# A fused cross-attention, batch-axis attention and mixture-of-experts kernel: the sum kept in place, the second normalisation shared between two engines, and the clock-keeping products moved

### Which function is being tuned?

```python
x = x + xattn(layernorm(x), ctx_1024, ctx_1024, mask)     # x 4x512x256, context 4x1024x256, 16 heads of 16
# the second block, on h = x (the sequence axis of its attention is the axis of length 4)
ln1 = layernorm(h, ln1_weight, ln1_bias)
q, k, v = split(ln1 @ qkv_weight.T)                       # 16 query heads, 4 key/value heads
scores = where(causal, einsum("sbhd,tbhd->bhst", q, k) * scale, least)
attn = einsum("bhst,tbhd->sbhd", softmax(scores), v)
h2 = h + attn @ proj_weight.T
ln2 = layernorm(h2, ln2_weight, ln2_bias)
gate = softmax(ln2 @ router_weight.T)                     # 8 experts, the 2 best of each token
out = h2 + sum over the two best e of gate_e * (gelu(ln2 @ w1[e]) @ w2[e])
```

### What was edited?

- The sum h of a step is written over x in the tile `xt`, so that each step has its own place; x_out has a semaphore for each step, "keep" waits for the copy of its own step's x to the output, and no longer for "res" or "n2" of step j-2. Two of these copies are issued earlier.
- The lists have four buffers instead of two, and the waits for the scatter of step j-2 are gone.
- "n2" does half of the normalised rows on ScalarE (two instructions instead of four); a new item "n2d" does the other half on VectorE. "T2" turns the first half when "n2" is done, and the second when "n2d" is.
- The table load behind a square root is put behind the n2, twin and first full2 items that follow it directly.
- The scheduler gets a "favour" added to the urgency of each kind of item, and a slack of 0.2 instead of 0.6.
- The products of the identity: 4 and 8 instead of 12 and 16 at two places ahead of the second block; new ones, 22 ahead of T2 of the last step and 3 ahead of the router of the last step.

```diff
@@ -117,7 +117,7 @@
     return order, index, before, steps, after
 
 
-SEAM = {GROUPS: 4, GROUPS + 1: 7, GROUPS + 2: 12, GROUPS + 3: 16}
+SEAM = {GROUPS: 4, GROUPS + 1: 7, GROUPS + 2: 4, GROUPS + 3: 8}
 FILL = 684
 FILL_AT = range(5, 62)
 
@@ -1020,8 +1020,9 @@
     work = {"firstd": ("DVE", 0.75), "moments": ("DVE", 1.8), "root": ("ACT", 0.25), "again": ("DVE", 0.8), "rates": ("DVE", 0.8), "first": ("ACT", 2.1), "T": ("PE", 0.5), "yout": ("ACT", 0.75),
             "qkv": ("PE", 1.5), "qkvout": ("ACT", 0.5), "score": ("DVE", 0.0, 1.45, 2.0, 2.5), "top": ("DVE", 0.95), "exps": ("ACT", 0.4), "shares": ("DVE", 1.45), "v0": ("ACT", 0.45),
             "mix": ("DVE", 0.0, 0.75, 1.0, 1.25), "ao": ("PE", 0.5, 1.0, 1.5, 2.0), "aout": ("ACT", 0.6), "keep": ("ACT", 2.1), "proj": ("PE", 1.0), "hadd": ("DVE", 0.75), "res": ("POOL", 1.4),
-            "stats": ("DVE", 1.2, 1.5), "rn": ("DVE", 0.45), "n2": ("ACT", 2.1), "twin": ("ACT", 1.05), "ids": ("DVE", 0.2), "T2": ("PE", 0.5), "full2": ("ACT", 0.8), "router": ("PE", 1.3),
+            "stats": ("DVE", 1.2, 1.5), "rn": ("DVE", 0.45), "n2": ("ACT", 1.1), "n2d": ("DVE", 0.75), "twin": ("ACT", 1.05), "ids": ("DVE", 0.2), "T2": ("PE", 0.5), "full2": ("ACT", 0.8), "router": ("PE", 1.3),
             "gates": ("DVE", 2.75), "rexp": ("ACT", 0.25), "rank": ("PE", 0.8), "place": ("DVE", 1.8), "scatter": ("POOL", 10.3)}
+    favour = {"ao": 3, "router": 3, "T2": -8, "T": 5, "moments": -8, "shares": 20, "gates": 5, "full2": 12, "twin": -8, "rexp": -12, "rn": -5, "n2d": 5, "stats": -8, "firstd": 3, "place": -8, "res": 8, "v0": 12, "score": -8, "keep": 20, "exps": -12, "rank": -5, "hadd": -5, "qkv": 3, "rates": 20, "first": 12, "qkvout": -8, "proj": 3, "root": -20, "n2": -8}
     tables = {"root": "root", "exps": "exp", "rexp": "exp"}
 
     needs = {("firstd", 0): [], ("moments", 0): [], ("root", 0, 0): [("moments", 0)], ("again", 0): [("root", 0, 0)], ("root", 0, 1): [("again", 0)], ("rates", 0): [("root", 0, 1)]}
@@ -1031,12 +1032,12 @@
 
     for j in range(QT):
         add(("first", j), ("rates", 0 if j > 0 else -1), ("T", j - 1, KC - 1))
-        add(("keep", j), ("rates", 0 if j > 0 else -1), ("res", j - 2), ("n2", j - 2), ("qkvout", j, B - 1))
+        add(("keep", j), ("rates", 0 if j > 0 else -1), ("qkvout", j, B - 1))
         for k in range(KC):
             add(("T", j, k), ("first", j), ("firstd", j if j == 0 else -1), ("yout", j - 1, k) if j < 2 else ("yout", j, 0) if k else ("yout", j - 1, KC - 1))
             add(("yout", j, k), ("T", j, k), ("qkv", j - 2, B - 1))
             add(("aout", j, k), ("ao", j, B - 1), ("proj", j - 2, B - 1))
-            add(("T2", j, k), ("n2", j), (("yout", j, 1) if j == QT - 1 else ("full2", j, 0)) if k else ("full2", j - 1, KC - 1) if j > 0 else ("yout", 1, 1))
+            add(("T2", j, k), ("n2", j), ("n2d", j), (("yout", j, 1) if j == QT - 1 else ("full2", j, 0)) if k else ("full2", j - 1, KC - 1) if j > 0 else ("yout", 1, 1))
             add(("full2", j, k), ("T2", j, k), ("router", j - 1))
         for s in range(B):
             add(("qkv", j, s), ("yout", j, KC - 1), ("qkvout", j - (s < 2), (s + 2) % B))
@@ -1055,10 +1056,11 @@
         add(("shares", j), ("exps", j))
         add(("res", j), ("hadd", j, 1))
         add(("root", j, 2), ("stats", j, 1))
-        add(("rn", j), ("root", j, 2), ("n2", j - 1))
-        add(("n2", j), ("rn", j), ("scatter", j - 2))
-        add(("twin", j), ("n2", j))
-        add(("ids", j), ("rn", j), ("scatter", j - 2))
+        add(("rn", j), ("root", j, 2), ("n2", j - 1), ("n2d", j - 1))
+        add(("n2", j), ("rn", j))
+        add(("n2d", j), ("rn", j))
+        add(("twin", j), ("n2", j), ("n2d", j))
+        add(("ids", j), ("rn", j))
         add(("router", j), ("full2", j, KC - 1), ("place", j - 1))
         add(("gates", j), ("router", j), ("place", j - 1))
         add(("rexp", j), ("gates", j))
@@ -1080,7 +1082,7 @@
         return {"scatter": 2.4, "res": 2.6}.get(n[0], 0.25) if work[i[0]][0] != "POOL" else 0.1
 
     def urgency(i):
-        return to_end[i] - 6 * i[1]
+        return to_end[i] - 6 * i[1] + favour.get(i[0], 0)
 
     to_end = {}
     while len(to_end) < len(needs):
@@ -1102,7 +1104,7 @@
             free[engine] = ended[item] = began[item] + cost_of(item)
         return began
 
-    began = listed(0.6)
+    began = listed(0.2)
     return sorted(needs, key=lambda i: began[i])
 
 
@@ -1131,9 +1133,8 @@
     stats = sb("stats2", [P, B, 6])
     mv = sb("mv2", [P, B, 2])
     varc, std, rstd, shift = (sb(n, [P, B]) for n in ("varc2", "std2", "rstd2", "shift2c"))
-    hs = [sb(f"h{i}", [P, B, D]) for i in range(2)]
     norm = sb("norm", [P, B, D])
-    lists = [sb(f"lists{i}", [P, 2, B, WIDE]) for i in range(2)]
+    lists = [sb(f"lists{i}", [P, 2, B, WIDE]) for i in range(QT)]
     full2 = sb("full2", [P, KC, 512])
     yT = [half[:, E_ - 2, :, :].bitcast(F32) for half in (w1_hi, w1_lo)]
     aT = [half[:, E_ - 1, :, :].bitcast(F32) for half in (w1_hi, w1_lo)]
@@ -1163,19 +1164,22 @@
     proj_bank = narrow[2]
     router_bank, rank_bank, total_bank = values[:, 0:B * E_], values[:, B * E_:2 * B * E_], values[:, 2 * B * E_:2 * B * E_ + E_]
     xv = xt[:, :, :].rearrange("p (s t) d -> p s t d", s=B)
+    hs = [xv[:, :, j, :] for j in range(QT)]
 
 
     pe_done, act_done, dve_done = sem("pe_done2"), sem("act_done2"), sem("dve_done2")
     dve_step = sem("dve_step2")
     first_in, const_in, router_in, small_in = sem("lncol_in"), sem("const_in2"), sem("router_in"), [sem("wqkv_in"), sem("wproj_in")]
-    expert_in, x_out = sem("expert_in"), sem("x_out")
+    expert_in, x_out = sem("expert_in"), [sem(f"x_out{j}") for j in range(QT)]
     sum_out = [sem(f"sum_out{j}") for j in range(QT)]
     scattered = [sem(f"scattered{j}") for j in range(QT)]
     table_set = sem("table_set")
 
+    LOAD_BEHIND = [("n2", j) for j in range(QT)] + [("twin", j) for j in range(QT)] + [("full2", j, 0) for j in range(QT)]
+
     ON_PE = ("T", "qkv", "ao", "proj", "T2", "router", "rank")
     ON_ACT = ("root", "first", "yout", "qkvout", "exps", "v0", "aout", "keep", "n2", "twin", "full2", "rexp")
-    ON_DVE = ("moments", "again", "rates", "score", "top", "shares", "mix", "hadd", "stats", "rn", "gates", "place", "ids", "firstd")
+    ON_DVE = ("moments", "again", "rates", "score", "top", "shares", "mix", "hadd", "stats", "rn", "gates", "place", "ids", "firstd", "n2d")
 
     def counted(kinds):
         n, out = 0, {}
@@ -1225,16 +1229,17 @@
                     sp.dma_start(dst[:, e, :, :].rearrange("p k n -> p (k n)").bitcast(F32), split_dram[("w1", "w2")[i]][e][n]).then_inc(expert_in, 16)
 
         sp.dma_start(lncol[:, :, :], io["lncol"]).then_inc(first_in, 16)
+        sum_rows = out.rearrange("(s t p) d -> t p s d", s=B, p=P)
         for i, (name, dst) in enumerate((("wqkv", qkvw), ("wproj", projw))):
             sp.dma_start(dst, io[name].rearrange("(k p) n -> p k n", p=P)).then_inc(small_in[i], 16)
+            sp.dma_start(sum_rows[i], xv[:, :, i, :]).then_inc(x_out[i], 16)
         for tile, name in ((iota, "iota"), (base[0], "region"), (below.bitcast(mybir.dt.uint16), "below"), (every.bitcast(mybir.dt.uint16), "every"), (steps39, "steps39"), (lane, "lane"), (turns, "turns")):
             sp.dma_start(tile[:, :], io[name]).then_inc(const_in, 16)
         sp.dma_start(tokid[:, :, :, :], io["tokid"]).then_inc(const_in, 16)
         sp.dma_start(upto[:, :, :], io["upto"]).then_inc(const_in, 16)
         sp.dma_start(router[:, :, :], io["router"].rearrange("(k p) n -> p k n", p=P)).then_inc(router_in, 16)
-        sum_rows = out.rearrange("(s t p) d -> t p s d", s=B, p=P)
-        for j in range(QT):
-            sp.dma_start(sum_rows[j], xv[:, :, j, :]).then_inc(x_out, 16)
+        for j in range(2, QT):
+            sp.dma_start(sum_rows[j], xv[:, :, j, :]).then_inc(x_out[j], 16)
         for e in range(E_ - 2):
             load_expert(e)
         sp.wait_ge(*by_pe("proj", QT - 1, B - 1))
@@ -1258,8 +1263,8 @@
                 j = item[1]
                 pool.wait_ge(*by_dve("hadd", j, 0))
                 pool.wait_ge(*by_dve("hadd", j, 1))
-                pool.wait_ge(x_out, 16 * QT)
-                pool.dma_start(sum_rows[j], hs[j % 2][:, :, :], accum_op=ALU.add).then_inc(sum_out[j], 16)
+                pool.wait_ge(x_out[j], 16)
+                pool.dma_start(sum_rows[j], hs[j][:, :, :], accum_op=ALU.add).then_inc(sum_out[j], 16)
             elif item[0] == "scatter":
                 j = item[1]
                 pool.wait_ge(*by_dve("place", j))
@@ -1267,7 +1272,7 @@
                 for i in range(2):
                     for s in range(B):
                         pool.indirect_dma_start(list_dram, bass.IndirectOffsetOnAxis(rows_to[:, j, i, s:s + 1], 0),
-                                                lists[j % 2][:, i, s, :].bitcast(U32), None).then_inc(scattered[j], 16)
```

(55 more changed lines are left out.)

### What did one profiled run look like?

One profiled execution on the slowest core, in us unless ns is written; L12 is line 12 of the kernel. 1 busy time (PEld: TensorE's weight loads), 2 busy tenths in 40 slices (PEclk: granted clock), 3 DMA queues, 4 the chain that ended last, 5 costly groups with the idle time before them and its releaser, 6 DMA issues. The chain is left out here.

```text
span 826.0 us, 13232 instructions
## 1 busy us (share of the span) xinstructions
PE 703.4 (85%) x4300; PEld 428.1 (52%) x4300; DVE 555.9 (67%) x916; ACT 492.6 (60%) x952; POOL 356.5 (43%) x262
## 2 busy tenths in 40 slices
PE   3356889999899999899989999989756489999996
PEld 2242334443444434344334333667546488999996
DVE  4949777778777777788987873368554435555563
ACT  2010577778667776577775778577444316677763
POOL 4964606176025382054569960000234432544434
PEclk9675799999999999999999999999777789999999
DMA  9575273868557482207868850099223745633321
GB/s 259 204 226 156 78 250 125 241 191 271 160 177 219 125 277 98 80 2 211 254 230 278 272 215 1 3 307 392 91 65 77 257 106 134 137 34 40 37 32 20
DMA packets 59718, 130.71 MB, mean 158 GB/s; under 512 B 8868, under 2 KB 26308, under 8 KB 58196
## 3 DMA queue, kind: packets, MB, share of 16 engines
q1 hardware_dynamic: 33364, 72.86, 27.2%
q0 software_dynamic: 16848, 35.95, 16.9%
q10 hardware_dynamic: 9440, 21.06, 8.5%
HBM read 80.80 MB, written 69.39 MB: 182 GB/s over the span
## 5 line engine op out<-in xcount | busy, mean ns | idle before, releaser
L757 DVE TENSOR_REDUCE mx<-wide 128x2 f32<-128x1024 f32 x256 | 305.2, 1222 | 83.5 <-PE wide L928 82.5
L616 ACT ACTIVATE probs<-narrow 128x512 f32<-128x512 f32 x488 | 267.1, 601 | 88.1 <-PE narrow L966 86.2
L966 PE MATMUL narrow<-qst,kst 51*128 51x512 f32 x488 | 179.8, 457 | 3.5 <-ACT probs L616 3.4
L928 PE MATMUL wide<-kst,qst 49*128 49x512 f32 x512 | 157.6, 470 | 20.5 <-DMA kst<-k_pieces 8.9
L966 PEld LDWEIGHTS narrow<-qst,kst 51*128 51x128 f32 x488 | 77.6, 187 | 143.8 <-ACT probs L616 95.4
L981 PE MATMUL values<-probs,vaug 128*17 128x512 f32 x1024 | 137.0, 608 | 1.4 <-ACT probs L616 0.8
L1721 POOL DMA_INDIRECT out<-res,token x39 | 60.7, 1557 | 90.1 <-DMA out<-res,token 64.8
L928 PEld LDWEIGHTS wide<-kst,qst 49*128 49x128 f32 x512 | 67.0, 195 | 42.1 <-DVE mx L757 25.9
L462 POOL TENSOR_TENSOR turn_b<-turn_a,tab 128x1024 f32<-128x1024 f32 x10 | 24.2, 2423 | 111.6 <-ACT turn_a L610 111.0
L1269 POOL DMA_INDIRECT list_rows<-lists,rows_to x32 | 33.4, 1044 | 65.0 <-DVE rows_to L1521 56.5
L1746 ACT ACTIVATE h_hi<-narrow 128x512 fp32r<-128x512 f32 x39 | 23.3, 598 | 41.4 <-PE narrow L1826 41.4
(11 more groups left out here) (280 smaller groups left out, 1335.0 us busy)
## 6 DMA issues: line engine op xcount, KB each, us to landing
list_rows<-in_w ACTq DMA_DIRECT2D x56, 342.0 KB, 5.0
kst<-k_pieces SPq DMA_DIRECT2D x14, 784.0 KB
k_pieces<-turn_a SPq DMA_DIRECT2D x16, 512.0 KB, 5.2
w_hi<-w_hi SPq DMA_DIRECT2D x16, 512.0 KB, 12.1
w_lo<-w_lo SPq DMA_DIRECT2D x16, 512.0 KB, 12.9
turn_a<-in_w POOLq DMA_DIRECT2D x11, 512.0 KB, 6.3
w_hi<-turn_b POOLq DMA_DIRECT2D x11, 512.0 KB, 3.0
w_lo<-turn_a POOLq DMA_DIRECT2D x11, 512.0 KB, 4.7
```

The source lines that it names most:

```text
L616: nc.scalar.activation(probs[:, n % NP, :], score_bank(n), ACT.Exp, scale=DK ** -0.5).then_inc(exp_done, 1)
L757: last = nc.vector.tensor_reduce(mx[quad % 2][:, qt, :, hp, kh], slot[:, :, :], axis=AX.X, op=ALU.max)
L928: last = nc.tensor.matmul(slot[:, i, :], qst[u % 3][r:r + R_MAX, h, P * qt:P * qt + P], kst[u % 3][r:r + R_MAX, h, 512 * kh:512 * kh + 512 ...
L966: nc.tensor.matmul(score_bank(n), kst[u % 3][r:r + R_ALL, h, P * kt:P * kt + P], qst[u % 3][r:r + R_ALL, h, :], start=True, stop=True).the ...
```

### How long did it take before?

| what | value |
|---|---|
| median of three runs | 832.9 us (832.36 to 833.14) |
| the profiled execution | 827.76 us, its span 826.0 us |
| busy: PE, DVE, ACT, POOL | 85%, 67%, 60%, 43% of the span |
| mean granted TensorE clock of the span | 0.932 |

### Did it help?

Run time went down by 2.9%.

The changed kernel takes 808.1 us (median of four runs, 805.3 to 810.3) against 832.6 us for the kernel before beside it (826.4 to 833.1). The ratio is 0.9714, with a 95% interval of 0.9675 to 0.9752: 23.8 us less, 20.6 to 27.1 by the interval. The forecast was 819 us, in a range of 811 to 829 us.

The account below looks back on a forecast made before the run. The second block was taken as bound by a chain through all engines, none full, twice through a DMA. Gains 8.7 + 2 + 4.8 - 1.5 = 14.0 us, so 832.9 - 14.0 = 818.9 us, predicted as 819 us, range 811 to 829 us.

Parts of the forecast that it names:

- The waits on the DMA: Second block: with h in place, ScalarE's two waits for the add of h go, 8.7 us gained.
- 2 us behind them: Second block: 2 us more gained because the router's inputs no longer queue behind "keep".
- the new priorities: Second block: reordered items make VectorE and TensorE wait elsewhere; with clock loss about 836 us; chance of slower 0.08.
- The last step: Last step of the second block: table load, normalisation, router and transposes together gain 4.8 us.
- a table load of 1.28 us: Last step of the second block: this load leaves the chain, 1.28 us gained.
- half of a normalisation of 1.98 us: Last step of the second block: the normalisation is halved, about 1.0 us gained.
- 25 dummy products: Last step: run while TensorE waits; router from 3.60 to 1.97 us, 1.6 us gained, transposes about 0.9 us.
- The small parts: Second block: 4.8 us gained, all in the last step, less 1.5 us for added VectorE work.
- VectorE's added work: Second block: four times some 0.8 us added, of which 1.5 us counted on the path as a loss.
- The seam: Ahead of the second block: fewer dummies let TensorE start at half clock, a few us lost; chance of slower 0.08.

### Why was the prediction wrong: the new order had no term in the sum and is worth 10 us?

The direction was right, the gain lies in the second block as was said, and the time came out 11 us below the forecast of 819 us and below its range: 808.1 us. The forecast summed 14.0 us of gain; the measured one is 23.8 us (20.6 to 27.1), and by the traces, from the last attention turn to the end, 20.4 us.

**The main cause of the measured gain** is that the second block's items run in another order, which the free places allow, so that VectorE, with the same work, is left idle for less of it. Half of the gain comes from the parts in the old order, and half from the order. With all parts of the change but the items in the old scheduler's order, the kernel was 13.6 us faster than before (10.8 us by the trace); with the new order too, 23.8 us (20.4 by the trace). The order alone is thus worth 10.2 us by the ratios (some 5 to 15, an estimate from their two intervals) and 9.6 us by the traces. From the block's start to the last list of rows VectorE was busy 75.0 us of 126.6 in the kernel before, 77.8 of 115.7 with all parts in the old order, and 78.1 of 104.6 in the changed kernel: its idle time went from 51.6 to 37.9 to 26.6 us, and TensorE's from 38.5 to 24.0 to 17.2 us. TensorE's granted clock rose too, in the second 40 us of the block from 0.78 to 0.83 to 0.91, and how much of the ten us came by the clock wasn't separated. The new order ends the last projection 84.4 us after the block's start, for 101.9 with the old order, as the attention of steps 2 and 3 no longer stands behind the routing of steps 0 and 1; the last two lists of rows are ready 5.7 and 11.2 us sooner than in the old order.

**The places and the order belong together.** In the changed kernel ScalarE writes the h of step 2 at 571.8 us and normalises that of step 0 at 583.2. With two buffers of h the first would wait for the second, which stands behind it in the same engine's order, so this order could not run at all; that follows from the program and was not tried. What a scheduler makes of the freedom is not settled by freeing it: with free places and every other part, but in the order that the scheduler gives without the added favours, the kernel was only 7.5 us faster than before.

**The waits on the DMA: 8.7 us and 2 us behind them, right for this part taken alone.** The forecast took ScalarE's 8.7 us of waits for the add of h, and 2 us more because the router's inputs no longer queue behind them. With nothing but free places the kernel was 9.0 us faster (5.3 to 12.7), and 9.6 us by the trace. The 10.7 us is inside that interval. On top of the small parts, though, free places in the old order moved the ratio by nothing (0.9833 and 0.9837) and the trace by 2.8 us, so this term can't simply be added to the others.

**The step that failed: the new order stood in the sum with nothing, and in the text only as a danger.** The forecast named the new priorities only as the way to a slower kernel, by which waits would turn up elsewhere. That way exists: the plain order of the scheduler is 16.3 us slower than the change. But the forecast had already seen VectorE idle for 33.1 us behind the router, in four waits, and counted of it only what lay behind ScalarE's DMA wait. With all parts in the old order that wait was 15.5 us, in the change 11.8. So the forecast took the idle time of the engines as fixed by what depends on what, where a good part was fixed by the order of the items: a term of nothing for what measured 10.2 us (9.6 by the traces).

The Trainium skill, Perfetto Trace Analysis, section Roofline, says that a kernel whose matmul and HBM utilization are both low is bound by latency, that is by stalls and dependencies. The trace agrees for this block by busy times, which are not the same as those utilizations, in that no engine was full: between 575.1 and 615.1 us of the kernel before TensorE was busy 24.3 us of 40, VectorE 23.1, and the DMA engines for 0.37 of the time.

**The last step: 4.8 us expected, and something else happened.** Three things were named: a table load of 1.28 us, half of a normalisation of 1.98 us, and 25 dummy products that "run while TensorE waits" and bring the router from 3.6 us to 1.97. From the last addition of h to the last list the kernel before took 16.8 us (644.99 to 661.75), all parts in the old order 13.7 us (638.50 to 652.22): 3.1 us gained, not 4.8. Measured from one list to the next, even that is gone: the last list followed the one before it by 17.7 us before, and by 17.5 us with the small parts alone and 17.3 us with all parts in the old order. In the changed kernel the last list followed the one before it by 11.9 us, but the stretch from the last addition of h took 19.7 us (620.85 to 640.55), longer than before, since the dummies ran past the moment when the rows were ready (627.6 us) and held the turn back to 633.0. They did not run in waiting time. It cost nothing because another limit had come up: GpSimd's queue. Its 24 scatters (indirect DMAs of the listed rows) of steps 1, 2 and 3 ran one behind the other from 620.0 to 650.9 us, 1.27 us each, and the last eight waited only 0.88 us for their list. Without the 25 dummies the list was ready 3.4 us sooner, and the kernel took the same time (808.7 us).

The Trainium skill, DMA: Bandwidth & Descriptors, section SWDGE vs HWDGE vs iDMA, says that a DMA which adds at its destination can only come from GpSimd. The trace agrees in so far as the four adds of h stand in GpSimd's queue, with the 32 scatters; no run tried them from another engine. In the changed kernel the add of step 3 stands behind the last scatter (650.88 us). SyncE waited for it, and GpSimd was the last engine to finish the block: its queue drained from 641.4 to 658.4 us (16.95 us), TensorE's to 657.3, and the first listed rows came into use at 658.6. SyncE's wait, and the last lines of GpSimd's and TensorE's queues:

```profile
SPq L1256 <- DMA out<-xt: 1.3, 1, 1.3
...
L1910 POOLq DRAIN  x1: 16948/16948/16948, 641.4 to 641.4; - x1
...
L1910 PEldq DRAIN  x1: 2173/2173/2173, 655.1 to 655.1; - x1
```

In the kernel before the add of step 3 went out at 654.4 us, ahead of the last scatters; GpSimd's queue had drained at 675.1 us, TensorE's at 676.9. So about 1 us of the block's 122.6 (658.4 - 657.3) is new, behind GpSimd's queue. The expert stage's own 1.1 us more (149.7 for 148.6) wasn't traced to a cause.

**The small parts: priced at 3.3 us, the second term that was mis-sized.** The forecast counted 4.8 us for them, all in the last step, and took off 1.5 us for VectorE's added work. VectorE has 3.1 us more of it; no run took it out alone. With the two buffers and the old order kept, and only the small parts changed (n2 in halves, later table loads, the seam, the dummies), the kernel was 13.9 us faster (10.2 to 17.5), and 8.0 us by the trace. By the trace they act in the earlier steps: of the 7.5 us by which the last list of rows was ready sooner, 7.3 us had been won by the list ahead of it, VectorE's wait for the router fell from 33.1 to 20.6 us, and three of the four routers ran in 2.25 us or less, where in the kernel before three of four took 3.58 us or more. The forecast counted these parts in none of these steps. That its 14.0 us come near the 13.6 us of all parts in the old order is luck: 10.7 us stood for 9.0 and 3.3 us for 13.9, and together the two come to 13.6.

**The seam** (the shorter row of dummies ahead of the block) was named as a risk to the clock. With the seam cut alone the block began 1.8 us sooner and the kernel was 3.4 us faster (0.6 to 6.2), though its one trace shows 1.5 of the 1.8 us lost again inside the block, where 12 products 16 us from its start took 5.81 us for 4.14. In the changed kernel the first turns of the block did run at half clock (1.54 us for eight, 1.06 before), yet VectorE's first score came 8.7 us after the block's start, for 8.9 before.

**What stays open.** The small parts alone (n2 in halves, table loads, seam, dummies) and free places take from the same idle time, since free places are worth 9 us alone and 2.8 us or nothing on top of the others; which of the small parts does it wasn't separated. Nor is it known why ratio and trace disagree. In every kernel with the short seam the ratio shows 2 to 6 us more than the trace from the last attention turn on (the change 3.4, the seam alone 3.4, the small parts 5.9), and in the only one with the long seam, free places alone, it shows 0.6 less. With one profile a kernel that can be chance in the stage ahead of the turn, or something that the short seam does to it.

### What carries over to other kernels?

Where no engine is full, ask what a wait forbids, not only how long it lasts: a buffer with two places fixes the order of steps, and the new order that it allowed was here worth nearly as much as everything else together. Price it from the idle time of the busiest engines (51.6 us for VectorE and 38.5 for TensorE here, of which 25 and 21 were won with all parts together), and test the order by itself, since the same freedom with another order gave only 7.5 us. Before adding products to keep a clock, see when their successor's inputs are ready, and what queue stands behind the result.

### What did the runs show of the hardware?

- An indirect DMA of 128 rows holds GpSimd's queue for 1.27 us (0.97 busy and 0.30 to issue) in most cases, a few for up to 2.2 us (1.91 busy); eight of the usual ones are 10.2 us, and 24 in a line made the queue the next limit.
- After 22 dummy products the router's 16 matmuls ran at the full clock (1.95 us); without them, behind 1.27 us of idle time and turns that took 1.94 us, they ran at half (3.58 us). Ahead of the expert stage an idle time of 3.54 us was followed by half clock (16 products in 3.62 us), one of 1.85 us by the full clock (1.95 us).
- With fewer dummies ahead of the block (4 and 8 for 12 and 16) the first products of the block ran as before, and the clock was lost 16 us later, behind 2.7 us of idle time that both kernels have: 12 products in 5.81 us for 4.14.
- The stage ahead of the second block, the same code in all kernels, ended anywhere from 524.4 to 531.6 us in eight profiles, with granted clocks from 0.95 to 1.00 in its second 100 us. A difference of a few us between the spans of two single profiles means nothing unless the stage that holds it is the one that was changed.
